# A new order of the setup on four engines, and a weight split moved behind the scatters, in an attention and mixture-of-experts layer

**Trace summary.** One profiled execution on the slowest core, in us unless ns is written; L12 is line 12 of the kernel. 1 busy time (PEld: TensorE's weight loads), 2 busy tenths in 40 slices (PEclk: granted clock), 3 DMA queues, 4 the chain that ended last, 5 costly groups with the idle time before them and its releaser, 6 DMA issues.

```text
span 184.2 us, 3926 instructions
## 1 busy us (share of the span) xinstructions
PE 175.4 (95%) x1372; PEld 168.9 (92%) x1372; DVE 137.4 (75%) x408; ACT 113.7 (62%) x275; POOL 87.8 (48%) x141
## 2 busy tenths in 40 slices
PE   7989999999999999999999999999999999999980
PEld 7888999999998998689999999999999999999970
DVE  0597768899898889776657999499976988947420
ACT  3347867869768687824659893595945929363000
POOL 4276373887978988576052344405324043040052
PEclk9999999999999999999999999999999999999997
DMA  5898896721211129495699229284194671700010
GB/s 168 224 367 268 287 256 177 299 89 61 92 59 57 71 78 280 152 282 182 183 342 305 105 83 384 103 262 197 62 332 175 185 276 53 231 32 17 4 69 28
DMA packets 23861, 31.67 MB, mean 172 GB/s; under 512 B 2728, under 2 KB 20649, under 8 KB 23840
## 3 DMA queue, kind: packets, MB, share of 16 engines
q1 hardware_dynamic: 21264, 26.32, 43.7%
q0 software_dynamic: 1616, 4.24, 6.5%
q10 hardware_dynamic: 960, 0.85, 1.4%
HBM read 23.02 MB, written 8.55 MB: 171 GB/s over the span
## 4 chain that ended last, share of the span: by engine, by line
PE 84%; DVE 8%; DMA 3%; issue 1%; POOLq 1%; SPq 0%; ACT 0%; DVEq 0%
PE banks_v L618 8%; PE banks_v L625 8%; PE banks_v L619 8%; PE banks_o L690 7%; PE bank_q L625 4%; PE bank_s L625 4%; PE bank_q L618 4%; PE bank_q L619 4%; PE bank_pT L625 4%; PE bank_pT L618 4%; PE bank_pT L619 4%; PE bank_s L618 4%; PE bank_s L619 4%; DMA sl<-in_x 3%; PE bank_xT L625 2%; PE bank_xT L618 2%
## 5 line engine op out<-in xcount | busy, mean ns | idle before, releaser
L579 POOL DMA_INDIRECT out<-y,goal x16 | 17.0, 1065 | 32.5 <-DVE y L1362 19.1
L966 ACT ACTIVATE w_high<-w_in_sb 128x1024 fp32r<-128x1024 f32 x22 | 22.9, 1056 | 3.7 <-DMA w_in_sb<-in_L_ffn_w 3.7
L569 POOL TENSOR_SCALAR var_g<-ss_g 128x2 f32<-128x2 f32 x8 | 4.9, 614 | 32.7 <-ACT s_row L1046 17.1
L1340 DVE TENSOR_TENSOR w_low<-w_in_sb,w_high 128x1024 fp32r<-128x1024 f32 x12 | 14.7, 1222 | 5.7 <-ACT w_high L966 5.6
L503 POOL DMA_INDIRECT slots<-row,slot x14 | 14.4, 1028 | 6.7 <-DVE slot L1259 3.3
L690 PE MATMUL banks_o<-vx,pT 128*128 128x266 f32 x64 | 16.5, 397 | 0.2 <-issue 0.2
L1067 ACT ACTIVATE h_high<-bank_xT 128x512 fp32r<-128x512 f32 x8 | 4.7, 594 | 18.4 <-PE bank_xT L625 18.4
L618 PE MATMUL banks_v<-w_high,h_high 128*128 128x256 f32 x64 | 16.0, 287 | 0.0
L619 PE MATMUL banks_v<-w_high,h_low 128*128 128x256 f32 x64 | 15.7, 283 | 0.0
L618 PE MATMUL bank_pT<-w_high,h_high 128*128 128x256 f32 x56 | 14.0, 287 | 0.0
L619 PE MATMUL bank_pT<-w_high,h_low 128*128 128x256 f32 x56 | 13.7, 283 | 0.0
(11 more groups left out here) (244 smaller groups left out, 650.6 us busy)
## 6 DMA issues: line engine op xcount, KB each, us to landing
w_in_sb<-in_L_ffn_w SPq DMA_DIRECT2D x12, 1024.0 KB, 6.6
vx<-in_L_ffn_w SPq DMA_DIRECT2D x4, 1024.0 KB, 5.9
sl<-slots SPq DMA_DIRECT2D x9, 266.0 KB, 4.6
slots<-empty SPq DMA_DIRECT2D x8, 266.0 KB, 3.8
sl<-in_x SPq DMA_DIRECT2D x8, 256.0 KB, 7.1
out<-row SPq DMA_DIRECT2D x7, 256.0 KB, 2.1
table_in<-in_tables SPq DMA_DIRECT2D x1, 292.0 KB, 6.0
w_in_sb<-in_L_conv_Wk SPq DMA_DIRECT2D x1, 256.0 KB, 3.5
```

Of the source, the lines that this page charges most:

```text
L579: nc.gpsimd.indirect_dma_start(out_rows, bass.IndirectOffsetOnAxis(ap=goal[j][:, c:c + 1].bitcast(u32), axis=0), y[j][:, c, :], None, boun ...
L966: nc.scalar.activation(high[e % 2][:, half, :], raw[:, half, :], ACT.Copy).then_inc(ready, 1)
L1340: step = nc.vector.tensor_tensor(w1_low[e % 2][:, c, :], w1_in_sb[:, c, :], w1_high[e % 2][:, c, :].bitcast(f32), ALU.subtract)
```

**Starting point.**

| | us |
|---|---|
| median of 3 executions (lowest, highest) | 185.8 (185.64, 186.1) |
| the profiled execution's own time | 186.05 |
| its span in the profile | 184.2 |
| TensorE matmuls busy (share of the span) | 175.4 (95%) |
| VectorE busy | 137.4 (75%) |
| ScalarE busy | 113.7 (62%) |
| GpSimd busy | 87.8 (48%) |
| mean granted TensorE clock (share of full) | 0.994 |

**Task.**

```python
# x is (8, 16, 16, 256): 8 images of 256 tokens; E = 8 experts, F = 1024, capacity 256
def conv(x):                       # attention along rows and along columns, one head
    q, k, v = x @ Wq.T + bq, x @ Wk.T + bk, x @ Wv.T + bv
    r = softmax(q.k over a row    - dist(w) / (2 sigma^2)) @ v
    c = softmax(q.k over a column - dist(h) / (2 sigma^2)) @ v
    return (r + c) @ Wo.T + bo
def ffn(t):                        # top-1 gate, each expert takes its first 256 tokens
    gates = softmax(t @ wg); idx = argmax(gates)
    di = tokens of each expert, by position, (E, 256, 256)
    h  = relu(di @ w1[e]);  eo = h @ w2[e]
    return gate * eo, put back to the tokens' places
x = x + conv(layernorm(x, 1e-6))
t = x as tokens
out = t + ffn(layernorm(t, 1e-5))
```

**Change tried.** In the setup the same instructions stand in another order on four engines. VectorE makes the low part of image 0 and the query bias ahead of the statistics of image 2, and the masks and the statistics of image 3 later; ScalarE normalises image 2 before it splits the first w1; GpSimd makes a first piece of the first w1's low part before the third reciprocal root; TensorE transposes Wo before image 0, runs 7 in place of 9 dummy matmuls, and makes the gate's sum after the first query.

The second w1's low part is made in turn 5 (piece 0), turn 6 (piece 1) and behind the last scatter (pieces 2 and 3). The third w1 is loaded in two chunks, each when its half of the buffer has been read.

```diff
-WARM_UP, WARM_WAIT = 10, 9
+WARM_UP, WARM_EYE, WARM_X = 10, 3, 4
-W1_LOW = {4: (0,), 5: (1,), 6: (2, 3)}
+W1_LOW = {5: (0,), 6: (1,)}
@@ sync
-            sp.wait_ge(w1_split, 2)
-            sp.dma_start(w1_in_sb[:, :, :], w1_view[2]).then_inc(w1_in, 16)
+            sp.wait_ge(w1_half_split, 1)
+            sp.dma_start(w1_in_sb[:, 0, :], w1_view[2][:, 0, :]).then_inc(w1_in, 16)
...
             for e in range(2, E):
+                if e == 4:
+                    sp.wait_ge(w1_split, 2)
+                    sp.dma_start(w1_in_sb[:, 1, :], w1_view[2][:, 1, :]).then_inc(w1_in, 16)
                 load_slots(e)
@@ gpsimd
             first_rstd(2)
+            first_w1_low(0)
             first_rstd(3)
-            first_w1_low(0)
             first_w1_low(1)
             first_rstd(4)
...
+                if n == 1:
+                    step.then_inc(w1_half_split, 1)
                 if n == 3:
                     step.then_inc(w1_split, 1)
...
             scatter_rows(B - 1)
+            for n in (2, 3):
+                second_w1_low(n)
@@ tensor
-            keep_warm(WARM_WAIT)
+            keep_warm(WARM_EYE)
             pe.wait_ge(eye_in, 32)
-            transpose_x(0)
             for c in range(DC):
                 for m in range(DC):
                     step = nc.tensor.transpose(ps_s[:, m, c * P:(c + 1) * P], wo_sb[:, c, m * P:(m + 1) * P], ident)
             step.then_inc(fold_wo, 1)
+            keep_warm(WARM_X)
+            transpose_x(0)
...
             step.then_inc(qbias_made, 1)
+            pe.wait_ge(a_ready, 1)
+            query(0)
             pe.wait_ge(wg_in, 16)
...
             step.then_inc(wgsum_made, 1)
-            pe.wait_ge(a_ready, 1)
-            query(0)
+            transpose_x(1)
             pe.wait_ge(wgc_ready, 1)
             fold_logits()
-            transpose_x(1)
             pe.wait_ge(wo_ready, 1)
@@ scalar
-            def split_w1(e, **which):
-                split_w(w1_high, (w1_in, 16 * (e + 1)), w1_in_sb, w1_high_ready, e, **which)
+            def split_w1(e, which=range(2)):
+                for c in which:
+                    split_w(w1_high, (w1_in, 16 * (e + 1 + (c if e == 2 else e > 2))), w1_in_sb, w1_high_ready, e, which=[c])
...
+            transposed_x(1)
+            normalised_x(2)
             split_w1(0, which=[0])
-            transposed_x(1)
             split_w1(0, which=[1])
...
             exponentials(0, [1])
-            normalised_x(2)
             query(1)
@@ vector
             spread()
-            first_norm(2)
             x_low(0)
...
+            first_norm(2)
             dve.wait_ge(wgsum_made, 1)
...
             dve.sem_inc(wgc_ready, 1)
-            masks()
-            first_norm(3)
             query_low(0)
...
             x_low(1)
+            masks()
+            setup.done()
             maxima(0, 0)
             maxima(0, 1)
+            first_norm(3)
             dve.wait_ge(m_high_ready, 1)
             low_part(m_low[:, :, 0:VW], ps_v[:, :, 0:VW], m_high[:, :, 0:VW]).then_inc(m_ready, 1)
             first_norm(4)
+            query_low(1)
             weights_both(0)
-            query_low(1)
             bias_rows()
```

More of the change, by code:

```diff
@@ L245, in build @@
         w1_high_ready, w1_split, w2_high_ready, w2_split = (sem(n) for n in ("w1_high_ready", "w1_split", "w2_high_ready", "w2_split"))
+        w1_half_split = sem("w1_half_split")
         row_free, y_free = sem("row_free"), sem("y_free")
```

**Predicted.** TensorE is busy nearly all the time, so only its waits for other engines can give time back. Setup 1.3 plus turn 4 1.0 makes 2.3 us: 185.8 - 2.3 = 183.5 us, range 182.7 to 185.0.

**Effect.** Faster: a run takes 1.1% less time than it did.

| | before | after |
|---|---|---|
| median, us | 185.72 | 183.52 |
| ratio of the times (95% interval) | | 0.9891 (0.9873 to 0.9909) |
| the profiled execution's own time | 186.05 | 183.48 |
| its span | 184.2 | 181.7 |
| mean granted TensorE clock | 0.994 | 0.996 |

The kernel became 2.0 us faster (185.72 x 0.0109; 1.7 to 2.4 by the interval); the medians themselves differ by 2.2. The two traces differ by 2.5 us, since the profiled execution of before lies 0.3 above its median. Every ratio here leaves out executions more than 1.5% above the fastest of the same kernel; where there were such, the text gives their times.

A forecast was written before the change was run, and what follows sets the result against it.

The forecast's parts named there:

- 1.3 us from the setup: Setup: image 0's low part and the query remainder start about 1.3 us earlier on VectorE, and TensorE keeps it.
- 1.0 from turn 4: Turn 4: removing GpSimd's piece of the second w1, which holds VectorE's 1.25 us slot instruction, gives back 1.0 us.
- The way to a slower end: Behind the scatters: two pieces hold VectorE's centring 2 x 1.27 us, setup gives half: 186.7 us; slower 0.05.

**Why the prediction was right.**

The prediction was 183.5 us (182.7 to 185.0), with two terms, 1.3 us from the setup and 1.0 from turn 4. Measured: 183.52, a gain of 2.0 us (1.7 to 2.4). The main causes, as the runs isolate them: TensorE no longer stands idle for VectorE in the setup (the new setup alone is 0.8 us faster, 0.4 to 1.1), and GpSimd's split of the second w1 no longer holds VectorE in turn 4 nor, with two pieces, in turn 6 (the w1 part alone is 1.1 us faster, 0.7 to 1.6). Both waits were foreseen. That the time came out to the tenth is luck: the setup gave 0.5 less than its term in time, and turn 6, which had no term, gave 0.36 in the traces.

Turn 4. The prediction read a loss of 1.0 from the lengths of the turns and tied it to VectorE's slot instruction, 1.25 us long because it ended with GpSimd's piece. Right: without the piece the instruction takes 0.16 us and turns 4 and 5 take 14.63 us in place of 15.52; with piece 0 alone put back into turn 4 (piece 1 in turn 5, none in turn 6) they take 15.53 and about 1.0 us of time is lost. Right too that the piece in turn 5 costs nothing, where VectorE has no statistics to make: its slot instruction is still held, for 1.03 us, and the turn keeps its length. But the slot instruction is not special. With the same piece behind the scatter of turn 4, two ranking instructions were held (0.98 us in place of 0.36), half of the loss stayed, 0.28 us was lost in the turns behind, and the kernel took 185.5 us against 185.7, a difference within the interval. So the cure is to take the piece out of the turn without slack; moving it within the turn to the one other place that was tried did not do.

Pieces 2 and 3. The prediction gave their move no gain. It is worth 0.36 us in the traces: from turn 6 to the first gathered transposes it takes 33.45 or 33.46 us in the two kernels that make them in turn 6 and have piece 0 ahead of the scatter, and 33.07 to 33.09 in the five that make them behind the scatters. The chains show where it goes. In turn 7 and behind it TensorE's small counting products need VectorE's choice of expert. Before, they come late twice, by 0.17 and 0.19 us:

```profile
69.68 0.18 PE banks_v L699
...
74.88 0.18 PE banks_v L699
```

and after, by neither:

```profile
67.49 0.03 PE banks_v L707
...
72.52 0.01 PE banks_v L707
```

In turn 6 of before the two pieces hold VectorE's ratio instruction for 0.62 us in place of 0.16. The load of the third w1 in two chunks, which moved with the pieces, was not tried by itself.

The setup. The prediction took the term from VectorE: its low part could start 1.3 us earlier, and the query remainder as well. They did, by 1.2 and 1.4. But what the end gains is time that TensorE loses, and the idle time recorded for it is only 1.15 us between 8 and 16 us before (6.85 busy of 8.00), of which 0.53 lies ahead of image 0's transposes, which start at 9.48 in both. The other 0.62 and 0.10 more by 18 us can be won, and Wo's transposes, 0.44 us of TensorE work, now run in the time before 9.48 in which dummy matmuls ran. That is 1.16 of the 1.28 that the two traces show. The rest is in waits that the idle column does not show in full. Counted from start to start, the product that needs the low part begins 0.69 us behind its predecessor before and 0.28 after, and the one that needs the query remainder 0.58 before and 0.13 after. That is 0.41 and 0.45 less, and with 0.44 for Wo 1.30 us. After, the low part is ready only 0.06 us before its product starts, so little is left to win there. In time the setup alone gave 0.8 (0.4 to 1.1), so this term was too large by 0.5 there, and its 1.3 lies outside that interval.

A part of VectorE's lateness was GpSimd's doing as well, which the prediction did not read. In before, a small instruction of the statistics ahead of the low part ends with GpSimd's:

```profile
11.43 0.61 POOL L460 TENSOR_TENSOR bo_wide<-bo_cols,ones_wide 128x256 f32<-128x256 f32 x1
...
11.46 0.61 DVE L1134 TENSOR_SCALAR mean_token<-mean_var 128x2 f32<-128x2 f32 x1
```

It takes 0.61 us where it otherwise takes 0.17. In the other two traces with the old setup it took 0.53 and 0.21, which is much of the reason why the old setup's length varies.

The low part and the query remainder each had to be early. With the statistics of image 2 back ahead of the low part TensorE waited 1.03 us for it and 0.9 us was lost. With the masks and the statistics of image 3 back ahead of the query remainder it waited 1.48 us and the whole gain was lost, in part by the wait and in part by a lower clock behind it. The old timeline already said that one early step would not be enough: VectorE is on the chain there with hardly a pause from 8 to 16 us, and moving one step ahead of another does not shorten that. Both steps were tested within the new order of the other engines. What the orders of TensorE, ScalarE and GpSimd are worth by themselves was not tested; for TensorE's only the 0.44 above is read from the traces.

The way to a slower end, GpSimd's two pieces holding VectorE's centring of the gathered rows, did not happen. The pieces end at 86.61 and the centring starts at 88.78 and takes 0.61 us for two, as before. The third w1's second chunk is issued at 87.57 and holds nobody on the chain.

The Trainium skill, "SBUF — State Buffer", section "SBUF: two separate sides", says that GpSimd and VectorE share one pair of ports that an instruction takes as an exclusive lock for its whole length, against VectorE operations in a two-port mode or with two inputs in SBUF. The traces agree for the small instructions with two inputs in SBUF (slot 1.24 for 0.16, ranking 0.98 for 0.36, ratio 0.95 for 0.16), and for those that read PSUM, which were not held: the low part of the hidden layer took 0.69 us beside GpSimd's piece at 84.16 and 0.69 without it.

**What to carry to other kernels.**

A side job on GpSimd costs the length for which it holds VectorE, and costs it only in stages where VectorE has no slack: compare the lengths of like turns, and put the job where VectorE is idle, or beside instructions that read PSUM. When setup work is reordered, size the gain by the time that the engine that sets the end loses, plus what of its own work moves into that time, and not by how much earlier the helper starts. Read that loss from start to start or from the lengths of like stretches, because the recorded idle time can be too small: in turn 5 of before it is 0.37 us, and the turn was 0.89 too long. Keep TensorE supplied through the setup: here a wait of 1.0 to 1.5 us was in some executions followed by a clock at half speed, which cost up to several times the wait.

**What the runs showed of the hardware.**

The granted clock fell after short waits. With the statistics of image 2 back ahead of the low part there was one wait of 1.03 us, in a stretch where TensorE was busy 3.38 of 4.00 and then 1.58 of 2.00 us. The clock went from 1.00 to 0.50 (2.4 to 1.2 GHz) and stayed there for about 10 us although TensorE was then busy without a pause; the eight products behind the first scores took 3.17 us in place of 1.96. Executions with this long drop took about 189 us for 184.6. It came in four of eleven executions. The kernel before was busy about as little in the same stretch (3.47 of 4.00, 1.58 of 2.00, 1.80 of 2.00) and its profiled execution kept 1.00; of its 51 timed executions none took more than 186.5 us. The w1 part alone was busy still less (3.27 of 4.00, 1.20 of 2.00) and kept 1.00 too. But one of ten executions of the kernel before with its first piece moved behind the scatter took 189.07 us at a mean clock of 0.976, so the old setup is not free of it. Idle time in these rows does not tell by itself which execution drops; what does was not tested. The Trainium skill, "TensorE: Matmul & The Clock Gate", section "Part 1: The HAM clock gate", says that the clock has two levels and follows how busy the engine has been; the two levels are what these rows show.

GpSimd's hold on VectorE reached the small instructions with two inputs in SBUF that met a piece: slot, ranking, ratio, and in the run with the masks put back a 16-column remainder that took 1.10 us in place of 0.17. It also reached one with a single input, the negated mean of the statistics (0.61 us for 0.17). It did not reach others with one input: beside a GpSimd piece the 16-column reduction took its 0.17 us (at 55.14 in after), a reciprocal 0.18 (at 65.46 in before) and the statistics themselves 0.75 for two (at 17.68 in after), as elsewhere.
